# Attention pipeline in a fused transformer block: three moves in the order of one batch, and two biases added by TensorE

## The edit

In step 7 TensorE does the fifth value product first, then the transposes of the shift columns for the next batch, and behind them the output projection of batch b - 1, which stood in step 6. VectorE adds the projection's result into x in step 0 of the next turn, behind its row maxima, instead of in step 7; before an expert phase and at the end it stays in step 7. The biases of q and k are added by one more matmul for each (three rows of ones times the bias in three bf16 parts), so ScalarE's and VectorE's two passes of 256 columns become one pass of 512. The constants for this are made at the start.

```diff
+            sp.dma_start(bias_rows[:, 0, :], bq.broadcast_to([P, D])).then_inc(attn_in, 16)
+            sp.dma_start(bias_rows[:, 1, :], bk.broadcast_to([P, D])).then_inc(attn_in, 16)
...
                     pe.matmul(o, w_hi[:], a_xt_hi[:], start=True, stop=False)
                     pe.matmul(o, w_hi[:], a_xt_lo[:], start=False, stop=False)
+                    pe.matmul(o.rearrange("p (t c) -> p t c", t=KT), bias_parts[:, which, :], bc(three_rows[:], 1, KT),
+                              start=False, stop=False)
                     mm = pe.matmul(o, w_lo[:], a_xt_hi[:], start=False, stop=True)
...
                     if s == 6:
                         if main:
                             weighted(b, par, 4)
+                    if s == 7:
+                        if main:
+                            weighted(b, par, 5)
+                        if ahead:
+                            wait(pe, A["o_ready2"], b)
+                            wait(pe, A["v_ready"], b + 2)
+                            wait(pe, A["shift_ready"], 2 * b + 2)
+                            turn_cols(b + 1, nxt, 0)
                         if behind:
                             wait(pe, A["o_ready2"], b)
                             for t in range(KT):
                                 o = banks[:, M[0], bass.ts(t, P)]
                                 pe.matmul(o, o_hi[:, bass.ts(t, P)], wo_hi[:], start=True, stop=False)
                                 pe.matmul(o, o_hi[:, bass.ts(t, P)], wo_lo[:], start=False, stop=False)
-                                pe.matmul(o, three_rows[:], bo_parts[:], start=False, stop=False)
+                                pe.matmul(o, three_rows[:], bias_parts[:, 2, :], start=False, stop=False)
                                 mm = pe.matmul(o, o_lo[:, bass.ts(t, P)], wo_hi[:], start=False, stop=True)
                             mm.then_inc(A["proj_done"], 1)
-                    if s == 7:
-                        if ahead:
-                            wait(pe, A["o_ready2"], b)
-                            wait(pe, A["v_ready"], b + 2)
-                            wait(pe, A["shift_ready"], 2 * b + 2)
-                            turn_cols(b + 1, nxt, 0)
-                        if main:
-                            weighted(b, par, 5)
                         if then:
                             pe.wait_ge(A["exp_done"], 16 * b + 16)
                             up(then, 1, held[1])
...
-                for which in range(2):
-                    i = act.activation(kq_hi[:, which, :], banks[:, M[0], bass.ts(which, L)], ACT.Identity,
-                                       bias=bias_col[:, which:which + 1])
-                i.then_inc(A["kq_hi_ready"], 1)
+                act.activation(kq_hi[:].rearrange("p w c -> p (w c)"), banks[:, M[0], :],
+                               ACT.Copy).then_inc(A["kq_hi_ready"], 1)
...
-                for which in range(2):
-                    i = dve.scalar_tensor_tensor(kq_lo[:, which, :], banks[:, M[0], bass.ts(which, L)],
-                                                 bias_col[:, which:which + 1], kq_hi[:, which, :], ALU.add, ALU.subtract)
-                i.then_inc(A["kq_ready"], 1)
+                dve.tensor_tensor(kq_lo[:].rearrange("p w c -> p (w c)"), banks[:, M[0], :],
+                                  kq_hi[:].rearrange("p w c -> p (w c)"), ALU.subtract).then_inc(A["kq_ready"], 1)
+
+            def add_projected(b):
+
+                wait(dve, A["proj_done"], b + 1)
+                wait(dve, A["x_added"], b)
+                xt = tile_cols(KT * b, KT)
+                dve.tensor_tensor(xt, banks[:, M[0], 0:KT * D], xt,
+                                  ALU.add).then_inc(A["x_added"], 1)
...
-                    if s == 7 and behind:
-                        wait(dve, A["proj_done"], b)
-                        wait(dve, A["x_added"], b - 1)
-                        xt = tile_cols(KT * (b - 1), KT)
-                        dve.tensor_tensor(xt, banks[:, M[0], 0:KT * D], xt,
-                                          ALU.add).then_inc(A["x_added"], 1)
+                    if s == 7 and behind and (b == NBATCH or b + 1 in PHASES):
+                        add_projected(b - 1)
+                    if s == 0 and b > 1 and b not in PHASES:
+                        add_projected(b - 2)
```

More of the change, by code:

```diff
@@ L271, in build @@
         wo_lo = sb("wo_lo", [P, P], BF16)
-        bias_col = sb("bias_col", [P, 2])
+        bias_rows = sb("bias_rows", [P, 3, D])
         k_rows = sb("k_rows", [P, 2])
         bv_b = sb("bv_b", [P, D])
-        bo_b = sb("bo_b", [P, D])
         lam_b = sb("lam_b", [P, 1])
@@ L302, in build @@
         o_lo = sb("o_lo", [P, L], BF16)
-        bo_parts = sb("bo_parts", [P, D], BF16)
+        bias_parts = sb("bias_parts", [P, 3, D], BF16)
         three_rows = sb("three_rows", [P, P], BF16)
@@ L317, in build @@
         high_ready = sem("high_ready")
+        bias_ready = sem("bias_ready")
         waits_met = sem("waits_met")
@@ L373, in _ @@
                 sp.dma_start(wstage[:, n, :], w).then_inc(attn_in, 16)
-            sp.dma_start(bias_col[:, 0:1], bq.rearrange("o d -> d o")).then_inc(attn_in, 16)
-            sp.dma_start(bias_col[:, 1:2], bk.rearrange("o d -> d o")).then_inc(attn_in, 16)
+            sp.dma_start(bias_rows[:, 0, :], bq.broadcast_to([P, D])).then_inc(attn_in, 16)
+            sp.dma_start(bias_rows[:, 1, :], bk.broadcast_to([P, D])).then_inc(attn_in, 16)
             sp.dma_start(bv_b[:], bv.broadcast_to([P, D])).then_inc(attn_in, 16)
-            sp.dma_start(bo_b[:], bo.broadcast_to([P, D])).then_inc(attn_in, 16)
+            sp.dma_start(bias_rows[:, 2, :], bo.broadcast_to([P, D])).then_inc(attn_in, 16)
             sp.dma_start(lam_b[:], lam.broadcast_to([P, 1])).then_inc(attn_in, 16)
@@ L637, in experts @@
                         pe.wait_ge(attn_pool_ready, 1)
+                        pe.wait_ge(bias_ready, 1)
                         project(0)
@@ L1538, in experts @@
                     if q == 0 and g == 0:
-                        dve.wait_ge(attn_in, 192)
                         key_constants()
@@ L1561, in key_constants @@
             def key_constants():
-                dve.tensor_scalar(bias_col[:, 0:1], bias_col[:, 0:1], QSCALE, None, ALU.mult)
                 iv = ident_f[:].rearrange("p (j c) -> p j c", c=32)
@@ L1574, in bias_constants @@
                 dve.memset(three_rows[:], 0.0)
-                done(dve.tensor_copy(bo_parts[:], bo_b[:]))
+                done(dve.tensor_scalar(bias_rows[:, 0, :], bias_rows[:, 0, :], QSCALE, None, ALU.mult))
+                done(dve.tensor_copy(bias_parts[:], bias_rows[:]))
                 for r in range(0, 96, 32):
                     dve.memset(three_rows[r:r + 1, :], 1.0)
[L1578 to L1581, removed]
+                done(dve.tensor_tensor(bias_rows[:], bias_rows[:], bias_parts[:], ALU.subtract))
+                dve.tensor_copy(bias_parts[32:33], bias_rows[32:33])
+                done(dve.tensor_copy(bias_parts[64:65], bias_rows[64:65]))
+                dve.tensor_tensor(bias_parts[64:65], bias_rows[64:65], bias_parts[64:65],
+                                  ALU.subtract).then_inc(bias_ready, 1)
             def band_constants():
```

## The program it belongs to

```python
x = x + 0.5 * ffn(layernorm(x))              # routed experts, top 2 of 12
x = x + attention(layernorm(x))
x = x + 0.5 * ffn(layernorm(x))

def attention(x):                            # x: 32 batches of 256 tokens, 128 features
    Q, K, V = (split_heads(x @ W.T + b) for W, b in ((Wq, bq), (Wk, bk), (Wv, bv)))   # 16 heads of 8
    scores = Q @ K.T / sqrt(8) + prior_lambda * mask
    out = merge_heads(softmax(scores) @ V)
    return out @ Wo.T + bo
```

## The kernel as it stood

| | |
|---|---|
| time, median of 3 runs | 1113.31 us (1110.09 to 1113.49) |
| the profiled execution: its time, its span | 1109.88 us, 1108.0 us |
| TensorE matmul busy | 918.2 us, 83% |
| VectorE busy | 913.3 us, 82% |
| ScalarE busy | 715.0 us, 65% |
| GpSimd busy | 611.5 us, 55% |
| chain that ended last | VectorE 39%, TensorE 37%, "issue" 12%, ScalarE 7% |

### Profiler output for the unedited kernel

One profiled execution on the slowest core, in us unless ns is written; L12 is line 12 of the kernel. 1 busy time (PEld: TensorE's weight loads), 2 busy tenths in 40 slices (PEclk: granted clock), 3 DMA queues, 4 the chain that ended last, 5 costly groups with the idle time before them and its releaser, 6 DMA issues.

```text
span 1108.0 us, 37108 instructions
## 1 busy us (share of the span) xinstructions
PE 918.2 (83%) x13728; PEld 625.4 (56%) x13728; DVE 913.3 (82%) x2428; ACT 715.0 (65%) x1402; POOL 611.5 (55%) x672
## 2 busy tenths in 40 slices
PE   3476868989899989899998898999898899886891
PEld 3364734558645568455854584555485555673671
DVE  6788856988899997898499988999888998875676
ACT  2262555667866677867865778666678666676771
POOL 6561555553364445554755365555376555557775
PEclk9986976999999999999999999999999999999996
DMA  9421439235422147225922373221364115373944
GB/s 294 134 45 32 123 102 283 64 85 126 119 65 61 56 103 163 69 66 89 220 60 71 83 175 89 61 63 57 81 153 123 58 57 128 73 173 97 167 104 112
DMA packets 205389, 118.74 MB, mean 107 GB/s; under 512 B 107520, under 2 KB 195938, under 8 KB 204960
## 3 DMA queue, kind: packets, MB, share of 16 engines
q1 hardware_dynamic: 189856, 89.27, 31.9%
q0 software_dynamic: 15360, 27.10, 9.6%
HBM read 35.20 MB, written 62.42 MB: 88 GB/s over the span
## 4 chain that ended last, share of the span: by engine, by line
DVE 39%; PE 37%; issue 12%; ACT 7%; POOL 3%; DMA 1%; DVEq 0%; SPq 0%; ACTq 0%; POOLq 0%
DVE row_max L1607 14%; PE banks L714 5%; DVE h_lo L1497 5%; PE banks L743 4%; PE banks L689 3%; PE banks L509 3%; PE banks L602 3%; ACT probs L1009 2%; PE banks L604 2%; PE banks L563 2%; PE banks L605 2%; PE banks L681 2%; PE banks L565 2%; PE banks L564 2%; DVE stats L1286 2%
## 5 line engine op out<-in xcount | busy, mean ns | idle before, releaser
L1009 ACT ACTIVATE probs<-banks 128x512 f32<-128x512 f32 x512 | 278.3, 597 | 176.9 <-PE banks L714 176.6
L1088 POOL DMA_INDIRECT xg<-xs,slots x240 | 247.5, 1031 | 204.6 <-PE banks L714 97.4
L1607 DVE TENSOR_REDUCE row_max<-banks 128x2 f32<-128x512 f32 x512 | 328.4, 684 | 16.7 <-PE banks L714 11.8
L1102 POOL DMA_INDIRECT big<-yg,slots x240 | 243.1, 1013 | 146.3 <-PE banks L714 60.3
L1497 DVE TENSOR_TENSOR h_lo<-h_f,h_hi 128x512 bf16<-128x512 f32 x208 | 140.9, 686 | 67.4 <-ACT h_hi L921 63.2
L602 PE MATMUL banks<-w_all,h_hi 128*128 (+1 forms) x832 | 156.2, 221 | 44.5 <-DVE h_lo L1497 42.8
L743 PE MATMUL banks<-probs,v_op 128*32 128x256 f32 x2048 | 181.4, 385 | 5.4 <-ACT ot_sb L1002 3.1
L919 ACT ACTIVATE h_f<-banks 128x512 f32<-128x512 f32 x208 | 125.4, 603 | 80.7 <-PE banks L565 74.6
L714 PE MATMUL banks<-band_parts,thirds 96*32 96x296 bf16 (+2 forms) x4096 | 174.6, 278 | 0.0
L681 PE MATMUL banks<-k_op,q_in 32*128 32x256 bf16 x1024 | 144.8, 280 | 19.9 <-DVE row_max L1607 19.8
L604 PE MATMUL banks<-w_all,h_hi 128*128 (+1 forms) x832 | 152.7, 221 | 0.1
(11 more groups left out here) (186 smaller groups left out, 1685.7 us busy)
## 6 DMA issues: line engine op xcount, KB each, us to landing
yg<-y_rows SPq DMA_DIRECT2D x84, 256.0 KB
q_in<-kq_kept SPq DMA_DIRECT2D x96, 64.0 KB
k_op<-kq_kept SPq DMA_DIRECT2D x96, 64.0 KB
xg<-zeros SPq DMA_DIRECT2D x2, 2944.0 KB, 10.6
xg<-zeros SPq DMA_DIRECT2D x2, 2432.0 KB, 13.6
kq_kept<-kq_hi SPq DMA_DIRECT2D x32, 128.0 KB
kq_kept<-kq_lo SPq DMA_DIRECT2D x32, 128.0 KB
xg<-xs,slots POOLq DMA_INDIRECT x240
```

The source lines that it names most:

```text
L1009: act.activation(probs[:, q % 2, u % 4, :], banks[:, ST[u % 2], :], ACT.Exp).then_inc(A["exp_done"], 1)
L1088: pool.indirect_dma_start(xg[q], bass.IndirectOffsetOnAxis(slots[:, q % 4, c, t:t + 1], 0), xs[:, NTH[q] % 2, t, :], None, bounds_check=CA ...
L1102: pool.indirect_dma_start(y_back[:, i, c, :], None, yg[q], bass.IndirectOffsetOnAxis(slots[:, q % 4, c, t:t + 1], 0)).then_inc(gathered[i] ...
L1607: dve.tensor_reduce(row_max[:, gp, :, qt, j], banks[:, MX[(16 * b + v) % 3], :].rearrange("p (k c) -> p k c", k=2), AX.X, ALU.max).then_in ...
```

## Measured

Change in run time: +0.78%.

| | before | after |
|---|---|---|
| time, median | 1112.43 us (10 runs, 1109.93 to 1113.93) | 1120.49 us (10 runs, 1117.97 to 1125.09) |
| the profiled execution's span | 1108.0 us | 1120.6 us |
| ratio | | 1.0078, 95% interval 1.006 to 1.0097 |

What follows compares the result with a forecast made beforehand. It took VectorE to bound most of a batch's eight steps, TensorE and ScalarE around step 0 to 3. Bias savings minus late sum and constants were put at about 2 us less: 1111.3 us, 8 in 10 between 1105 and 1117.

Steps and rivals of the forecast that it cites:

- The late sum: Sum into x behind step 0's maxima: takes 0.41 us, up to 0.2 us back as earlier maxima; costs 0 to 3 us.
- the chain of waits: Who holds up whom in a batch: VectorE for most of eight steps, TensorE and ScalarE around step 0 to 3.
- The slower way it named: VectorE full in steps 0 to 3, the sum's old place empty: 0.25 us per batch, 1119 us; chance of slower 0.16.
- The new order on TensorE: Step 7, value product ahead of the transposes: fills an idle stretch that does not hold up the chain; valued at nothing.
- The biases: Low part of q and k, two VectorE passes become one: 0.05 to 0.15 us in 31 batches, 1.5 to 4.5 us saved.
- the reciprocal's wait for the transposes: Behind the low part, VectorE's reciprocal waits for the output's transposes, giving back part of some 0.18 us per batch.
- The constants at the start: Larger bias constants made at the kernel's start: cost about 0.5 us, once.
- The sum itself: The forecast's total over its terms for the whole kernel: about 2 us less.

## Review

### Why the prediction was wrong

The prediction said 1111.3 us, between 1105 and 1117; the kernel takes 1120.5 us. **The main cause of the loss is the sum's new place on VectorE, behind the row maxima of step 0: it makes the stretch from VectorE's merge of step 7 (L1627, the row shifts added into q) to that of step 3 longer by 0.33 us in 23 of 24 batches. With the sum alone put back into step 7, these stretches lose 7.5 us, all that they had gained, and the median falls from 1120.5 to 1115.8 us; with the sum alone moved late in the kernel before, they gain 7.9 us, and the median rises from 1112.4 to 1119.6 us (6.2 us by the ratio, 4.7 to 7.9).** The second cause is TensorE's new order in the six turns ahead of an expert phase: put back alone, the kernel took 1116.3 us. By the medians the two are close (4.7 and 4.2 us each, when taken out); that the sum is the larger is read from the merges.

Point by point:

- **The late sum, priced at 0 to 3 us in all.** This step failed most. It took it that up to 0.2 us of the 0.41 would come back as an earlier start of the maxima of step 0, and that the rest would show in only some of the batches. Nothing came back: these maxima start 2.00 us behind the merge both with the sum in front of them and without it, because TensorE's raw products for them wait for a maximum that ends just before. The prediction had that row, the 0.27 us wait of L681 for a maximum at 708.50 us, and used it to value the reordering at nothing, but not to see that the place of the sum was a hole that VectorE can't leave earlier. It also had the chain of waits go over to TensorE and ScalarE around steps 0 to 3, where VectorE would have time to spare. But combines (VectorE adds an expert layer's result into x, in two halves of 0.34 and 0.35 us) stand in step 0 or behind it in nearly every batch, and with them VectorE has no wait between the maxima of step 0 and the columns of step 2. Batch 29, the one with no combine, is the control. Its maxima of step 1, in the kernel before and in the kernel after:

```profile
921.79 1.29 DVE L1607 TENSOR_REDUCE row_max<-banks 128x2 f32<-128x512 f32 x2 [0.50 <-PE banks L714]
```

```profile
934.35 1.29 DVE L1607 TENSOR_REDUCE row_max<-banks 128x2 f32<-128x512 f32 x2 [0.17 <-PE banks L717]
```

The sum fits into the wait that is there, 0.50 us before and 0.17 after, and the stretch is 8.29 us before and 8.28 after.

- **The slower way it named, 1119 us by 0.25 us per batch.** Its mechanism is what happened: VectorE full in steps 0 to 3, and the place that the sum left empty. It had only 0.16 of the chances for any slower outcome. That its time comes so near is in part luck: 0.25 us in 31 batches stand for 0.33 us in 23, and the 4.2 us of TensorE's order are not in it.
- **The new order on TensorE, valued at nothing.** In ordinary turns this was nearly right: the stretch from the merge of step 3 to that of step 7 is the same before and after to 0.01 us in 12 of the 24 (9.62 us in most of these), and with the old order put back these turns together gave 0.4 us. But one turn was taken for all. In the six turns ahead of an expert phase TensorE is late, not waiting, when it comes to the transposes; the value product in front of them costs 0.44 to 0.68 us each time, 3.8 us in all.
- **The biases, counted as 1.5 to 4.5 us gained.** The size held, at its lower end: alone, they make the kernel 1.8 us faster (0.6 to 3.0). The step had it right that the reciprocal's wait for the transposes takes part of the saving; it takes all of it in most batches (VectorE waited there twice in the kernel before, 23 times with the biases by TensorE), and most of the gain comes from seven batches where combines stand in step 3.
- **The constants at the start, 0.5 us.** No run shows this cost apart from the spread of single executions: VectorE's first merge comes between 165.90 and 167.06 us in the four kernels that have the larger constants, and at 165.94 and 167.67 us in the two that do not.
- **The sum itself.** The middles of the terms, 3 us gained against 1.5 for the late sum and 0.5 for the constants, give 1 us less, not 2. This moves nothing that is said here.

The parts add up, by the stretches: 7.5 for the sum, 4.2 for the order, 1.8 back from the biases, 9.9 us; measured are 8.7 us by the ratio, with an interval of 6.7 to 10.8. The profiled executions differ by 12.6 us. About 2.7 us of that lies between the first and the fourth merge (37.38 instead of 34.69 us), where the trace after shows a lower granted clock; the first merge comes 1.1 us later, and the expert phases and the end are 1.3 us shorter. Stretches of both, TensorE alone; the columns are stretch, its length and the busy time in it (with instructions), granted clock, DMA share, GB/s. Before:

```profile
180.00:184.00 4.00, 1.16 (x14) 0.89 1.12 337
184.00:193.00 9.00, 8.21 (x100) 0.50 0.75 238
193.00:200.00 7.00, 6.88 (x136) 0.97 0.37 97
```

After:

```profile
180.00:184.00 4.00, 1.97 (x32) 1.00 1.09 323
184.00:193.00 9.00, 7.61 (x93) 0.52 0.87 278
193.00:202.00 9.00, 8.28 (x110) 0.53 0.28 77
```

A granted clock of 0.50 is 1.2 GHz, 1.00 is 2.4 GHz. In the 4 us ahead of the fall TensorE was busy for 1.16 us before and 1.97 us after; the clock came back at about 193 us before, and at about 202 us after. The same distance of merges was 34.0 us with the changed kernel's sum put back, 35.4 with its order put back, and 34.0 and 34.6 in the kernel before with the late sum alone and with the biases alone. So none of these four, each with a part of the change, has the 2.7 us, but each is one execution; what decides when the clock comes back was not isolated.

### What to carry to other kernels

An idle gap in front of an instruction is a place in which other work is free; before moving work out of it, ask whether the instruction behind it can start any earlier, and who releases it. If it can't, the work is paid in full wherever the engine's list has no hole. And a reordering that fills a wait in the ordinary turn has to be read in the extraordinary ones too (first, last, next to another phase), where the same instruction may not be waited for but be late.

### What the runs showed of the hardware

An instruction of VectorE costs less than its own duration when another stands ready: the sum is listed with 0.41 us, but the next instruction starts 0.34 us after it, and the batch grew by 0.33 us (721.02 and 721.36 us in the kernel after; merges 8.86 instead of 8.53 us apart). The Trainium skill, "VectorE: DVE Perf Modes", section "The DRAIN you can't avoid", says that a next operation that is not held starts before the pipe has emptied, and the trace agrees.

The granted clock can dip in the middle of dense work. In the execution with TensorE's order put back, TensorE was busy for 8.94 of the 10 us in front and without a pause in the dip, which goes down to the level of 1.2 GHz:

```profile
494.00:504.00 10.00, 8.94 (x161) 1.00 0.24 76
504.00:507.50 3.50, 3.50 (x56) 0.52 0.18 49
507.50:514.00 6.50, 6.47 (x122) 1.00 0.13 33
```

The stretch from merge to merge in which that lies took 9.45 us, where its neighbours took 8.86 us.
